# A three-stage pipelined kernel with its fill and drain written out, weight splits moved, dummy matmuls added and one sum moved to another engine

**Profiler page.** One profiled execution on the slowest core, in us unless ns is written; L12 is line 12 of the kernel. 1 busy time (PEld: TensorE's weight loads), 2 busy tenths in 40 slices (PEclk: granted clock), 3 DMA queues, 4 the chain that ended last, 5 costly groups with the idle time before them and its releaser, 6 DMA issues.

```text
span 354.2 us, 10328 instructions
## 1 busy us (share of the span) xinstructions
PE 322.8 (91%) x3840; PEld 309.6 (87%) x3840; DVE 305.9 (86%) x680; ACT 214.6 (61%) x415; POOL 172.4 (49%) x289
## 2 busy tenths in 40 slices
PE   0187999999999999999999999999999999999554
PEld 0176999999999999999999999999999999999454
DVE  4588889999999999999999999999997996988551
ACT  2257367767576775766675776757675657454440
POOL 4735427462636455473636364564625363453431
PEclk9999999999999999999999999999999999999987
DMA  7601101000202020100202010200000000000000
GB/s 255 215 0 31 34 1 33 10 22 2 61 3 62 0 61 5 38 25 2 61 2 62 2 62 0 62 21 13 2 32 3 31 2 31 1 31 2 32 30 30
DMA packets 11664, 12.15 MB, mean 34 GB/s; under 512 B 992, under 2 KB 11232, under 8 KB 11616
## 3 DMA queue, kind: packets, MB, share of 16 engines
q1 hardware_dynamic: 11328, 11.44, 10.2%
q10 hardware_dynamic: 288, 0.07, 0.1%
HBM read 7.31 MB, written 4.19 MB: 32 GB/s over the span
## 4 chain that ended last, share of the span: by engine, by line
PE 86%; POOL 4%; issue 3%; DVE 3%; DMA 1%; ACT 1%; SPq 0%; POOLq 0%; ACTq 0%; DVEq 0%
PE bank L596 36%; PE bank L588 25%; PE bank L580 6%; PE bank L681 5%; PE bank L697 5%; PE bank L712 5%; PE bank L670 2%; PE bank L724 2%; DMA w_f<-in_w 1%; POOL w_lo L161 1%; POOL rstd L210 1%; ACT xn L272 1%; DVE w_lo L161 1%; POOL w_hi L159 1%; DVE stats L395 1%
## 5 line engine op out<-in xcount | busy, mean ns | idle before, releaser
L219 POOL TENSOR_TENSOR xr_lo<-xrT,xr_hi 128x512 fp32r<-128x512 f32 x32 | 43.0, 1343 | 101.7 <-ACT xr_hi L298 101.7
L272 ACT ACTIVATE xn<-x,shift,rstd 128x256 f32<-128x256 f32 x96 | 52.1, 591 | 24.5 <-POOL shift L213 24.4
L580 PE MATMUL bank<-ident,xn 128*128 128x128 f32 x192 | 30.6, 283 | 19.8 <-ACT xn L272 19.8
L596 PE MATMUL bank<-w_hi,xr_hi 128*128 128x256 f32 x128 | 37.8, 295 | 4.3 <-POOL xr_lo L219 4.3
L580 PEld LDWEIGHTS bank<-ident,xn 128*128 128x128 f32 x192 | 21.8, 144 | 22.5 <-issue 20.8
L588 PE MATMUL bank<-xk_hi,w_hi 128*128 128x256 f32 x128 | 39.3, 307 | 2.2 <-DVE xk_lo L435 2.1
L488 DVE TENSOR_TENSOR attn<-bank,decay 128x512 f32<-128x512 f32 x64 | 40.9, 682 | 0.1
L304 ACT ACTIVATE reluT<-bank 128x512 f32<-128x512 f32 x32 | 18.9, 589 | 34.8 <-PE bank L588 34.8
L395 DVE BATCH_NORM_STATS2 stats<-x 128x6 f32<-128x256 f32 x96 | 35.6, 412 | 4.9 <-DMA x<-in_x 4.7
L596 PE MATMUL bank<-w_hi,ka_hi 128*128 128x256 f32 x128 | 38.6, 301 | 0.4 <-DVE ka_lo L443 0.4
L228 POOL TENSOR_TENSOR state_bd<-state,mask 128x256 f32<-128x256 f32 x32 | 23.6, 738 | 31.3 <-DVE state L505 31.3
(11 more groups left out here) (78 smaller groups left out, 1084.2 us busy)
## 6 DMA issues: line engine op xcount, KB each, us to landing
x<-in_x SPq DMA_DIRECT2D x16, 256.0 KB, 3.0
x_out<-y SPq DMA_DIRECT2D x16, 256.0 KB, 2.5
w_f<-in_w SPq DMA_DIRECT2D x7, 256.0 KB, 5.4
decay<-in_decay SPq DMA_DIRECT2D x1, 512.0 KB, 6.2
decq<-in_decq SPq DMA_DIRECT2D x1, 256.0 KB, 5.5
deck<-in_deck SPq DMA_DIRECT2D x1, 256.0 KB, 5.1
mask<-in_mask SPq DMA_DIRECT2D x1, 128.0 KB, 5.1
ident<-in_ident ACTq DMA_DIRECT2D x1, 64.0 KB, 2.9
```

Of the source, the lines that this page charges most:

```text
L219: pool.tensor_tensor(xr_lo[f][n % 2][:], xrT[f][n % 2][:], xr_hi[f][n % 2][:].bitcast(F32), ALU.subtract).then_inc(xr_lo_ready[f], 1)
L272: act.activation(xn[s][n % 2][:, t, :], x[n % len(x)][:, t, :], ACT.Identity, bias=shift[s][n % 2][:, t:t + 1], scale=rstd[s][n % 2][:, t: ...
L580: mm = pe.transpose(halves(B_T[s])[:, g, t * P:(t + 1) * P], xn[s][n % 2][:, t, g * P:(g + 1) * P], ident[:])
L596: mm = pe.matmul(halves(b)[:, t, :], xt[:, g, cols], wt[:, g, :], start=(j == 0), stop=(j == 5))
```

**Starting point.**

| what | value |
|---|---|
| time, median of 3 executions (lowest to highest) | 356.47 us (356.36 to 356.67) |
| the profiled execution's own time | 356.1 us |
| its span in the trace | 354.2 us |
| mean granted TensorE clock | 0.99 |
| TensorE (PE) busy, records | 322.8 us (91%), 3840 |
| VectorE (DVE) busy | 305.9 us (86%) |
| ScalarE (ACT) busy | 214.6 us (61%) |
| GpSimd (POOL) busy | 172.4 us (49%) |

**Reference program.**

```python
def ffn(x, W_r, W_k, W_v, mu_r, mu_k):
    x_prev = jnp.concatenate([zeros, x[:, :-1, :]], axis=1)
    xr = mu_r * x + (1.0 - mu_r) * x_prev
    xk = mu_k * x + (1.0 - mu_k) * x_prev
    r = sigmoid(xr @ W_r.T)
    k_act = square(relu(xk @ W_k.T))
    return r * (k_act @ W_v.T)

def retention_step(S, qc, kc, vc):                    # one chunk, per head
    o = ((qc @ kc.T) * D) @ vc + (qc * decay_q) @ S
    S_new = decay_s * S + (kc * decay_k).T @ vc
    return S_new, o

x = x + 0.5 * ffn(layernorm(x), ...)
x = x + retention(layernorm(x) @ Wq, layernorm(x) @ Wk, layernorm(x) @ Wv) @ Wo
x = x + 0.5 * ffn(layernorm(x), ...)
```

**Patch.** The change does the following.

- The lists of ScalarE, VectorE, GpSimd and TensorE have no `outside` test and no common round for all i: the calls of the first rounds and of the last ones are written one by one, each in an order of its own, and a loop remains for the middle. The loop's order differs from before too.
- TensorE's waits for free banks are plain `wait_ge` calls, and the stages have other PSUM banks.
- A weight's split is two calls, `split_high` and `split_low`. They are spread over VectorE, GpSimd and ScalarE (`split_high_act`) and stand between other calls.
- The loads of blocks 1, 2 and 3 stand between the weights' loads, and each table has its own semaphore.
- TensorE runs 8 and 10 dummy matmuls (`keep_warm`, which was defined and not called before) around the transposes of block 1. Their output is overwritten.
- `add_ffn2` runs on VectorE.

The diff, cut to its core ("..." marks what is left out; in TensorE's loop the removed lines are left out, they stand in the kernel above):

```diff
--- before.py
+++ after.py
@@ -102,16 +102,17 @@
             return bank[b][:].rearrange("p (g t) -> p g t", g=2)
 
 
-        B_T = {FFN1: 2, RET: 3, FFN2: 5}
-        B_HID, B_GATE, B_OUT = {FFN1: 3, FFN2: 5}, {FFN1: 6, FFN2: 6}, {FFN1: 0, FFN2: 5}
-        B_Q, B_KEY, B_VAL, B_KROW = 7, 3, 0, 3
-        B_SCORES = (1, 7, 4, 2)
-        B_OT, B_U, B_Y = 2, (0, 7), 2
+        B_T = {FFN1: 4, RET: 1, FFN2: 5}
+        B_HID, B_GATE, B_OUT = {FFN1: 0, FFN2: 4}, {FFN1: 2, FFN2: 2}, {FFN1: 6, FFN2: 7}
+        B_Q, B_KEY, B_VAL, B_KROW = 7, 5, 3, 5
+        B_SCORES = (4, 7, 6, 1)
+        B_OT, B_U, B_Y = 5, (3, 0), 3
 
 
         w_loaded = [sem(f"w_loaded{w}") for w in range(7)]
         ident_loaded, mu_loaded = sem("ident_loaded"), sem("mu_loaded")
-        tables_loaded = sem("tables_loaded")
+        decq_loaded, deck_loaded, gstate_loaded = sem("decq_loaded"), sem("deck_loaded"), sem("gstate_loaded")
+        mask_loaded, decay_loaded = sem("mask_loaded"), sem("decay_loaded")
         w_hi_ready = [sem(f"w_hi_ready{w}") for w in range(7)]
         w_lo_ready = [sem(f"w_lo_ready{w}") for w in range(7)]
...
-        def outside(n):
-
-            return not 0 <= n < NB
-
-        def split(engine, w):
+        def split_high(engine, w):
             engine.wait_ge(w_loaded[w], 16)
             engine.tensor_copy(w_hi[w][:], w_f32[w][:]).then_inc(w_hi_ready[w], 1)
+
+        def split_low(engine, w):
             engine.wait_ge(w_hi_ready[w], 1)
             engine.tensor_tensor(w_lo[w][:], w_f32[w][:], w_hi[w][:].bitcast(F32), ALU.subtract).then_inc(w_lo_ready[w], 1)
 
...
             load_x(0)
             load_w(W_K)
+            load_x(1)
             load_w(W_R)
+            load_x(2)
             load_w(W_V)
-            load_x(1)
+            load_x(3)
             for w in (W_Q, W_KEY, W_VAL, W_O):
                 load_w(w)
-            for table, source in ((decq, decq_in), (deck, deck_in), (gstate, gstate_in), (mask, mask_in), (decay, decay_in)):
-                sp.dma_start(table[:], source).then_inc(tables_loaded, 16)
-            for n in range(2, len(x0)):
-                load_x(n)
+            for table, source, loaded in ((decq, decq_in, decq_loaded), (deck, deck_in, deck_loaded), (gstate, gstate_in, gstate_loaded),
+                                          (mask, mask_in, mask_loaded), (decay, decay_in, decay_loaded)):
+                sp.dma_start(table[:], source).then_inc(loaded, 16)
             for n in range(NB + 4):
-                load_x(n + len(x0))
-                store_y(n - 4)
+                if n + len(x0) < NB:
+                    load_x(n + len(x0))
+                if n >= 4:
+                    store_y(n - 4)
...
-            def one_round(i):
+            inverse_std(FFN1, 0)
+            split_low(pool, W_K)
+            inverse_std(FFN1, 1)
+            xr_low(FFN1, 0)
+            inverse_std(FFN1, 2)
+            split_low(pool, W_Q)
+            xr_low(FFN1, 1)
+            inverse_std(RET, 0)
+            inverse_std(FFN1, 3)
+            split_low(pool, W_KEY)
+            xr_low(FFN1, 2)
+            inverse_std(RET, 1)
+            split_low(pool, W_O)
+            spread_state(0, 0)
+            inverse_std(FFN1, 4)
+            inverse_std(FFN2, 0)
+            spread_state(1, 0)
+            xr_low(FFN1, 3)
+            inverse_std(RET, 2)
+            inverse_std(FFN1, 5)
+            spread_state(0, 1)
+            spread_state(1, 1)
+            xr_low(FFN2, 0)
+            inverse_std(FFN2, 1)
+            xr_low(FFN1, 4)
+            inverse_std(RET, 3)
+            for i in range(6, 16):
                 inverse_std(FFN1, i)
-                if i == 0:
-                    split(pool, W_V)
-                    split(pool, W_Q)
-                    split(pool, W_KEY)
...
+            def split_high_act(w):
+                act.wait_ge(w_loaded[w], 16)
+                act.activation(w_hi[w][:], w_f32[w][:], ACT.Copy).then_inc(w_hi_ready[w], 1)
+
...
+            normalize(FFN1, 0, x0)
+            split_high_act(W_R)
+            evacuate_T(FFN1, 0)
+            normalize(FFN1, 1, x0)
+            xk_high(FFN1, 0)
+            evacuate_T(FFN1, 1)
+            xr_high(FFN1, 0)
+            relu(FFN1, 0)
+            square_high(FFN1, 0)
+            square(FFN1, 0)
+            xk_high(FFN1, 1)
+            split_high_act(W_Q)
+            normalize(FFN1, 2, x0)
+            sigmoid(FFN1, 0)
+            split_high_act(W_KEY)
+            xr_high(FFN1, 1)
+            relu(FFN1, 1)
+            evacuate_T(FFN1, 2)
+            square_high(FFN1, 1)
+            square(FFN1, 1)
+            normalize(RET, 0, x1)
+            xa_high(0)
+            sigmoid(FFN1, 1)
...
+            def add_ffn2(n):
+                dve.wait_ge(gated[FFN2], n + 1)
+                dve.wait_ge(y_stored[n % 2], 16 * (n // 2))
+                dve.tensor_tensor(y[n % 2][:], x2[n % 2][:], gatedx[FFN2][0][:], ALU.add).then_inc(xout_ready[FFN2], 1)
+
...
+            layer_stats(FFN1, 0, x0)
+            split_high(dve, W_K)
+            layer_stats(FFN1, 1, x0)
+            split_low(dve, W_R)
+            difference(FFN1, 0)
+            mix_k(FFN1, 0)
+            mix_r(FFN1, 0)
+            xk_low(FFN1, 0)
+            difference(FFN1, 1)
+            split_high(dve, W_V)
+            layer_stats(FFN1, 2, x0)
+            mix_k(FFN1, 1)
+            split_low(dve, W_V)
+            square_low(FFN1, 0)
+            mix_r(FFN1, 1)
+            xk_low(FFN1, 1)
+            gate(FFN1, 0)
+            add_ffn1(0)
+            layer_stats(RET, 0, x1)
+            split_high(dve, W_VAL)
+            layer_stats(FFN1, 3, x0)
...
+            for i in range(7, 16):
+                update_state(0, i - 5)
+                difference(FFN1, i - 2)
+                gate(FFN2, i - 7)
+                xk_low(FFN2, i - 6)
+                square_low(FFN1, i - 3)
+                mix_k(FFN1, i - 2)
+                scale_state(1, i - 5)
+                update_state(1, i - 5)
+                o_low(i - 5)
+                xa_low(i - 4)
+                mix_r(FFN2, i - 6)
+                mix_r(FFN1, i - 2)
+                xk_low(FFN1, i - 2)
+                add_ffn2(i - 7)
+                gate(FFN1, i - 3)
+                add_retention(i - 5)
+                scale_state(0, i - 4)
+                layer_stats(FFN2, i - 5, x2)
+                add_ffn1(i - 3)
+                decayed_query(i - 4)
+                layer_stats(RET, i - 3, x1)
+                decayed_key(i - 4)
+                square_low(FFN2, i - 6)
...
+            layer_stats(FFN2, 15, x2)
+            square_low(FFN2, 14)
+            difference(FFN2, 15)
+            mix_k(FFN2, 15)
+            mix_r(FFN2, 15)
+            xk_low(FFN2, 15)
+            gate(FFN2, 14)
+            square_low(FFN2, 15)
+            add_ffn2(14)
+            scale_state(1, 15)
+            gate(FFN2, 15)
+            add_ffn2(15)
+            update_state(1, 15)
 
         @block.tensor
...
-            def scores(n, group, last):
-                if outside(n):
-                    return
+            def scores(n, group, first=False, last=False):
                 g, c = group // TILES, group % TILES
-                pe.wait_ge(q_ready, n + 1)
-                pe.wait_ge(key_ready, n + 1)
+                if first:
+                    pe.wait_ge(q_ready, n + 1)
+                    pe.wait_ge(key_ready, n + 1)
...
+            transpose_T(FFN1, 0)
+            pe.wait_ge(w_hi_ready[W_K], 1)
+            keep_warm(3, 8)
+            pe.wait_ge(xnT_ready[FFN1], 1)
+            transpose_T(FFN1, 1)
+            keep_warm(3, 10)
+            hidden(FFN1, 0, 0)
+            hidden(FFN1, 0, 1)
+            gate(FFN1, 0, 0)
+            gate(FFN1, 0, 1)
+            ffn_out(FFN1, 0, 0)
+            ffn_out(FFN1, 0, 1)
+            pe.wait_ge(relu_ready[FFN1], 1)
+            hidden(FFN1, 1, 0)
+            hidden(FFN1, 1, 1)
+            pe.wait_ge(xnT_ready[FFN1], 2)
+            transpose_T(FFN1, 2)
+            pe.wait_ge(gate_ready[FFN1], 1)
+            gate(FFN1, 1, 0)
+            gate(FFN1, 1, 1)
+            transpose_T(RET, 0)
+            pe.wait_ge(gated[FFN1], 1)
+            ffn_out(FFN1, 1, 0)
+            ffn_out(FFN1, 1, 1)
+            query(0, 0)
+            key(0, 0)
+            query(0, 1)
+            key(0, 1)
+            pe.wait_ge(relu_ready[FFN1], 2)
+            hidden(FFN1, 2, 0)
+            pe.wait_ge(xnT_ready[FFN1], 3)
+            transpose_T(FFN1, 3)
+            hidden(FFN1, 2, 1)
+            pe.wait_ge(key_ready, 1)
+            key_rows(0)
...
+            for i in range(6, 16):
+                gate(FFN1, i - 2, 1)
+                ffn_out(FFN2, i - 6, 1)
+                intra(i - 4)
+                pe.wait_ge(relu_ready[FFN1], i - 1)
+                outer(1, i - 4)
+                inter(1, i - 4)
+                pe.wait_ge(attn_ready[3], i - 3)
+                transpose_T(RET, i - 3)
```

(195 more changed lines are left out.)

666 lines of the change are left out of this document (464 added, 202 removed).

**Estimate beforehand.** The prediction took TensorE to bound the middle, so only fill and drain gain: 6.0 us of fill and 4.4 us of drain off 356.5 us give 346.1 us, with a range of 341.5 to 351.0 us.

**Effect.** Faster: a run takes 1.8% less time than it did.

| | before | after |
|---|---|---|
| time, median (lowest to highest) | 356.44 us (356.36 to 356.67) | 349.60 us (349.26 to 349.94) |
| span of the profiled execution | 354.2 us | 347.7 us |
| TensorE busy, records | 322.8 us, 3840 | 325.6 us, 3858 |
| steady round (mean of eight) | 19.59 us | 19.74 us |

The ratio is 0.9821 with a 95% interval of 0.9802 to 0.9840: the kernel is 6.8 us faster. The forecast was 346.1 us.

What follows compares the result with a forecast made beforehand.

Steps and rivals of the forecast that it cites:

- TensorE bounds the middle, so only fill and drain give time: Steady rounds: TensorE busy 120.00 of 120.00 us; the change acts in the other 39 us of the 354.2 us span.
- Fill: 6.0 us, from GpSimd's splits, the clock and earlier blocks: First blocks: 3.4 us from spreading the splits, 1 from the clock, 1.6 from starting blocks 1 and 2 earlier.
- The dummies raise the clock, 1 us: Fill: dummy matmuls bring the 21 matmuls after the first hidden one from 0.212 toward 0.115 us; 1 of 2 us counted.
- The rounds keep the same matmuls, so nothing is counted for them: Steady rounds, 16 of 19.7 us: the matmuls stay the same, so no gain or loss is counted.
- Drain: 4.4 us, from the retention output ahead of one more group (1.4), xk_lo out of a queue (1.2), the last sum (0.6) and less waiting (1.2): Last blocks: earlier retention output, xk_lo no longer behind gatedx, last sum on VectorE and less waiting save 4.4 us.
- VectorE's extra sum and GpSimd's lost one cancel: Rounds: VectorE gets 0.69 us more in each, GpSimd, which slows it, loses 1.68; expected to cancel.
- The way to slower, VectorE's queue stalls TensorE in each round: Rounds: TensorE stalls 1.2 us in each of ten, taking back all 10.4 us and more, giving 358 us; slower 0.04.

**Why the prediction was right in direction and range and too large by 3.5 us.**

Measured were 349.6 us against 346.1 forecast and 356.4 before: -6.8 us and not -10.4. The main cause of the gain is that GpSimd's work went out of two places where other engines waited for it: the weight splits in the first rounds, and the last sum of FFN2. Spreading the weight splits over three engines is worth 4.3 us (with the fill left in the loop's order and no dummies, the kernel took 354.51 us with the splits in one run on GpSimd and 350.20 with them spread). The sum on VectorE is worth 3.2 us by itself (in the kernel before, that one move gave 352.96 us). The written-out order of the calls gives little: 0.6 us in the fill, dummy matmuls included (350.20 against 349.60 us), and 1.1 us in the drain (350.72 with the loop run on to the end).

Against these stands the loop's new order, 1.6 us over all rounds, and 0.9 us by which the kernel with the splits in one run is behind the kernel before at 60 us of work. That is 4.3 + 3.2 + 0.6 + 1.1 - 1.6 - 0.9 = 6.7 of the 6.8 us. The parts were measured in different kernels, each with some 0.4 us of doubt, so the close agreement is partly luck.

- *TensorE bounds the middle, so only fill and drain give time.* Right: TensorE is busy 120.00 of 120.00 us in the steady part of both kernels, and a lead or a loss made in the fill is carried on unchanged by the loop (the kernel before with GpSimd's splits moved to rounds 1 and 2 was 3.36 us behind at 40 us of work and, to 0.01 us, at 130).
- *Fill: 6.0 us, from GpSimd's splits, the clock and earlier blocks.* Near in size, 5.8 us by the work that TensorE had done, and right in its first cause, but the parts met by luck. Hidden, the first product with a weight, started at 13.66 us, 4.2 us earlier and not 3.4 (without the dummies in front of it, at 12.56); the lead was 5.2 us at 2 us of work, where 4.4 were counted. What later blocks added was 0.6 us and not 1.6.
- *The dummies raise the clock, 1 us.* The size is near (without them the kernel took 351.23 us, 1.6 more), the way was not. They do give the first products the fast step, but in the profile of the kernel after hidden starts 1.0 us behind the xk_lo that it needs (0.1 us in three other kernels with the same fill, where the clock rose between 10.6 and 11.3 us, while the dummies ran, and not at 13.7), and at the first FFN output only 0.2 to 0.4 us are left. The larger part is, by the traces, a chance of phase: without them VectorE's sum of block 0 starts 0.2 us behind a GpSimd pass and takes 1.62 us and not 0.69, TensorE idles for 2.9 us and not 1.3, and the granted clock is 0.66 in the 5 us from 26.
- *The rounds keep the same matmuls, so nothing is counted for them.* This is the step that failed. The loop's new order costs 0.15 us in each round (19.74 against 19.59 us, TensorE never idle in either), 1.6 us in all, and the hand-over from fill to loop 1.4 us, of which 1.21 is one wait of the scores of block 2 for qT. Together that is 3.0 us of the 3.5 by which the forecast was too low. The same calls in another order are not the same time: what a product costs depends on what stands beside it. A half product (six matmuls of 256 columns) behind float32 transposes or the small products of the retention steps by 0.77 to 0.81 us, and so does one just ahead of the scores or of intra; one between other half products steps by 0.68 to 0.71. Moving the transposes of the key back to the scores changed the round by 0.03 us; the rest of the 0.15 is read from the steps only.
- *Drain: 4.4 us, from the retention output ahead of one more group (1.4), xk_lo out of a queue (1.2), the last sum (0.6) and less waiting (1.2).* The total, 3.7 us, was near by luck, as two of the four terms were wrong. The retention output moved ahead gave no lead on TensorE (2.8 us at 283 us of work, -0.6 at 292); what counts there is only the last block's chain. The wait of xk_lo is gone as forecast (it starts 0.05 us behind the end of xk_hi in the last block and not 1.17), but with the loop run on to the end it is gone as well; what it and the less waiting are worth was not isolated. The sum was mis-sized by a factor of five: I priced its own duration in the last block, 1.26 against 0.69 us, and it was worth 3.2 us, because GpSimd's sum of the block before stretched VectorE's last xrT from 0.88 to 1.90 us and the last gate started 1.47 us later; the last two products took 4.4 us at a granted clock of 0.67 and not 3.2 at 1.00, which may be chance.
- *VectorE's extra sum and GpSimd's lost one cancel.* Right for the old order: with the sum moved the round stayed at 19.59 us. In the new order the move is what keeps the round: with the sum back on GpSimd, in the one place tried, it is 20.20 us, and the whole kernel 356.36 us, no faster than before.
- *The way to slower, VectorE's queue stalls TensorE in each round.* It did not come with the sum on VectorE, but it came, with 0.5 us a round, when the sum stood on GpSimd: VectorE's ka_lo took 1.77 us and not 0.69.

The Trainium skill's page "SBUF — State Buffer", section "Who interferes with whom", says that a VectorE instruction with two SBUF inputs contends with a GpSimd instruction that reads SBUF, and that the order of issue decides which one waits. The trace agrees: with GpSimd's sum running from 115.96 to 117.62 us, VectorE's ka_lo (two SBUF inputs) started at 116.39 and ended at 118.16, 0.54 us behind it (the sum itself took 1.66 us, and 1.26 in the last block); and of two nearly simultaneous passes at 21 us the one that started first kept its 0.69 us in the kernel after, and the other one did so in the kernel without dummies (1.29 us, with VectorE at 1.62).

What stays open: where 0.12 of the 0.15 us per round come from was not isolated by a run. Nor was what puts the kernel with the splits in one run 0.9 us behind the kernel before; the loads' order, the other PSUM banks and the loop's order in the first rounds act there together, and none of them was tried alone. The 4.3 us were measured with the new loop; in the old one only a place was tried where the splits hold up the first RET block, and it took 3.6 us more than before.

**What to carry to other kernels.**

Price an operation on GpSimd by what it does to the VectorE passes beside it, not by its own duration: look in the timeline for the VectorE rows that are twice their usual length (1.77, 1.90 and 1.62 us against 0.69 or 0.88 here), and see who waits for them. Before writing out fill and drain call by call, move the few operations that block a queue for which others wait; here two such moves gave 7.5 us and all of the written order 1.7. A move that puts them in front of the first block of the next stage costs instead (3.6 us here). When the order of a loop changes on a saturated TensorE, count its round again from the steps, and keep the small float32 operations in few runs.

**What the runs showed of the hardware.**

- A change between float32 transposes or the small products of the retention and 256-column fp32r products costs TensorE about 0.1 us: a half product of six matmuls takes 0.77 to 0.81 us behind them or just ahead of the scores or of intra, 0.87 in one place of the kernel before with small products on both sides, and 0.68 to 0.71 otherwise, while the engine counts as busy all along. Four transposes take 0.36 us ahead of a half product and 0.53 ahead of the scores.
- An idle time costs again where the clock falls with it. After an idle time of 2.9 us near 25 us, without the dummies, the granted clock of the 5 us from 26 was 0.66; after one of 1.3 us, in the kernel after, it was 1.00. After one of 5.8 us before 33 us, with the splits moved to rounds 1 and 2, it was 0.60 in the next 7 us, with 39 matmuls against 81 in the kernel before. Matmuls step by 0.21 us at the slow level and by 0.115 at the fast one. The Trainium skill's page "TensorE: Matmul & The Clock Gate", section "What's actually happening", says that the gate passes all clock pulses or half of them, 2.4 or 1.2 GHz; the two steps agree.
- A difference of 0.2 us in the start of one pass, here from 18 dummy matmuls, stands by the traces behind most of 1.6 us at the end, by one collision of VectorE and GpSimd.
